# Attention wraps from PSUM, an earlier filter, routing operands in PSUM and two more subtracts on GpSimd

**Profile.** How to read it: one execution, slowest core, us unless ns; L and a number is a source line. 1 busy time by engine, 2 the same in 40 slices (tenths; PEclk the granted TensorE clock), 3 DMA queues, 4 the chain that set the end, 5 groups by cost and what they waited for, 6 DMA issues and landing times.

```text
span 152.4 us, 2311 instructions
## 1 busy us (share of the span) xinstructions
PE 126.8 (83%) x582; PEld 75.1 (49%) x583; DVE 108.3 (71%) x203; ACT 82.4 (54%) x114; POOL 83.1 (55%) x84
## 2 busy tenths in 40 slices
PE   0489981999999999989729928999999999998830
PEld 0473541455454444379323414567766577655520
DVE  0036579489999999978689935999999854545320
ACT  0477695949598200934799633866578323332300
POOL 6007799079998997799550563025665352222040
PEclk9999997589999999999555999999999999999998
DMA  3979999999995000000008033002201121100000
GB/s 103 337 186 322 391 410 412 409 407 413 409 410 215 2 0 0 0 2 4 0 0 278 0 83 76 15 0 71 58 15 64 41 69 42 38 34 21 16 34 4
DMA packets 10315, 20.55 MB, mean 135 GB/s; under 512 B 1469, under 2 KB 6624, under 8 KB 10304
## 3 DMA queue, kind: packets, MB, share of 16 engines
q1 hardware_dynamic: 8752, 17.86, 31.6%
q0 software_dynamic: 1056, 2.51, 5.8%
q10 hardware_dynamic: 496, 0.03, 0.2%
HBM read 18.26 MB, written 2.53 MB: 136 GB/s over the span
## 4 chain that ended last, share of the span: by engine, by line
DVE 32%; issue 23%; PE 20%; POOL 9%; DMA 5%; ACT 5%; DVEq 1%; POOLq 0%; SPq 0%; ACTq 0%
PE banks L917 7%; POOL out_dram L376 6%; DVE att L610 6%; DVE ring L601 6%; DVE ring L598 5%; POOL xcs L367 3%; DVE qT L545 3%; DMA xcs<-in_ctx_dram 3%; DMA xcs<-rows_dram,fetch 3%; PE banks L805 2%; PE banks L827 2%; DVE stats L551 2%; PE banks L852 2%; PE banks L828 1%; PE banks L829 1%
## 5 line engine op out<-in xcount | busy, mean ns | idle before, releaser
L917 PE MATMUL banks<-store_w,ring 128*128 x264 | 46.8, 327 | 2.8 <-DVE ring L724 1.1
L348 POOL TENSOR_TENSOR ring<-kT 128x440 f32 (+1 forms) x32 | 34.4, 1106 | 15.7 <-DVE kT L545 8.9
L917 PEld LDWEIGHTS banks<-store_w,ring 128*128 128x128 f16 x264 | 24.9, 98 | 19.3 <-issue 4.7
L454 ACT ACTIVATE store_w<-store_w 128x1024 f16<-128x1024 f32 x24 | 24.4, 1048 | 14.7 <-PE banks L829 14.7
L376 POOL DMA_INDIRECT out_dram<-ring,store x11 | 11.1, 1006 | 33.8 <-DVE ring L746 33.8
L459 ACT ACTIVATE store_w<-store_w x24 | 23.1, 1042 | 1.8 <-DMA store_w<-in_L_ffn_down_w_dram 1.8
L361 POOL TENSOR_TENSOR store_w<-store_w 128x1024 f16<-128x1024 f32 x10 | 21.1, 2135 | 4.2 <-ACT store_w L454 4.2
L367 POOL DMA_INDIRECT xcs<-rows_dram,fetch x11 | 13.9, 1264 | 11.2 <-DVE store L707 6.3
L827 PE MATMUL banks<-ring,store_w 128*128 128x416 f32 x32 | 16.1, 586 | 3.9 <-DVE ring L601 3.9
L610 DVE TENSOR_REDUCE att<-ring 128x1024 f32 (+1 forms) x16 | 19.2, 1203 | 0.0
L720 DVE TENSOR_TENSOR store_w<-store_w 128x1024 f16<-128x1024 f32 x14 | 17.0, 1217 | 0.0
(11 more groups left out here) (118 smaller groups left out, 146.5 us busy)
## 6 DMA issues: line engine op xcount, KB each, us to landing
store_w<-in_L_ffn_gate_w_dram SPq DMA_DIRECT2D x8, 512.0 KB, 13.9
store_w<-in_L_ffn_up_w_dram SPq DMA_DIRECT2D x8, 512.0 KB, 14.6
store_w<-in_L_ffn_down_w_dram SPq DMA_DIRECT2D x8, 512.0 KB, 15.1
store_w<-kpad_dram SPq DMA_DIRECT2D x4, 512.0 KB, 5.8
rows_dram<-ring SPq DMA_DIRECT2D x1, 1036.0 KB, 5.2
xcs<-in_ctx_dram SPq DMA_DIRECT2D x2, 512.0 KB, 4.8
xcs<-in_x_dram SPq DMA_DIRECT2D x2, 512.0 KB, 8.2
xcs<-rows_dram,fetch POOLq DMA_INDIRECT x11, 3.5
```

The source lines that it names most:

```text
L348: nc.gpsimd.tensor_tensor(kv[:, u, a].rearrange("p (r n) -> p r n", r=APART), strided(k, 0, [(B, APART), (1, SB)]), strided(k, LEFT * B, [ ...
L454: nc.scalar.activation(part(q, 0), whole(q), ACT.Copy).then_inc(high_made, 1)
L917: mm = nc.tensor.matmul(out, x_parts[:, x_low, k * P:k * P + P], w.rearrange("p o n -> p (o n)"), start=first, stop=(k == chunks - 1 and x ...
```

**Old kernel.**

| what | value |
|---|---|
| median of 3 runs | 153.57 us (152.48 to 154.55) |
| the profiled execution, its own time | 154.16 us |
| its span in the trace | 152.4 us |
| PE, PEld, DVE, ACT, POOL busy | 126.8, 75.1, 108.3, 82.4, 83.1 us |
| granted TensorE clock at 20 to 26, 26 to 34, 34 to 56 us (share of full) | 0.93, 0.63, 1.00 |
| granted TensorE clock at 65 to 76, 76 to 85, 104 to 152 us | 0.86, 0.60, 0.99 |
| starts of VectorE's L598 for heads 4, 5, 6 | 35.94, 38.26, 40.58 us |
| VectorE, 128x64 fp32 operations of the routing (L655, L674) | 225, 224 ns |

**Computes.**

```python
def _L0_xattn_ref(k, v, q, ssm_kernel, D, head_dim):
    kv = jnp.einsum('bhil,bhjl->bijhl', k_, v_)
    ...
    y = jnp.fft.irfft(kv_f * kernel_f, n=fft_size)[..., :L]     # causal convolution of each pair with the head's filter
    out = y + kv * D[None, None, None, :, None]
    out = jnp.einsum('bijhl,bhil->bjhl', out, q_)
...
def _L0_ffn_ref(hidden_states, router_w, gate_w, up_w, down_w):
    route = jax.nn.sigmoid(x @ router_w)
    max_ind = jnp.argmax(route, axis=1)
    for e in range(num_experts):
        h = jax.nn.silu(x @ gate_w[e]) * (x @ up_w[e])
        out = out + jnp.where((max_ind == e)[:, None], h @ down_w[e], 0.0)
    out = out * max_prob
...
x = x + jnp.tanh(g_xattn[0]) * _L0_xattn_ref(ctx, ctx, _layernorm(x), ssm_kernel, D, 8)
x = x + jnp.tanh(g_ffn[0]) * _L0_ffn_ref(_layernorm(x), router_w, gate_w, up_w, down_w)
# x, ctx: (8, 128, 256); 16 heads of 8 channels; 8 experts of width 512
```

**Modification.** The wrapped channels of q, and those of the first half batch of k, are copied by VectorE straight from the PSUM banks instead of from the SBUF tiles that ScalarE has just written. The padded filter is written to DRAM from SP's queue ahead of the loads of x; the router weights and gates go by that queue too. The layer norm's statistics are split, with the root's table loaded at the start, and GpSimd's pair products run without the wait for q. Operands of the routing operations (`enz`, `cand`, `place`, `top` and others) live in PSUM banks 3 and 4, two copies to `xrow` go to ScalarE, and the block compare is shortened. GpSimd does twelve of the low subtracts, all ahead of its gathers, instead of ten; VectorE does two fewer, and ScalarE makes two high parts earlier.

```diff
...
     assert KF * L == PIECE and H * L == AHEAD * PIECE
-    POOL_LOWS = 10
+    POOL_LOWS = 12
     EARLY = 12
...
         mv = [bank[7][:, 0:2 * B].rearrange("p (b s) -> p b s", b=B), mv_2[:, :, :]]
+        homes = [0]
+        def home(n):
+            homes[0] += n
+            return bank[3][:, homes[0] - n:homes[0]]
+        enz = home(B * E).rearrange("p (b e) -> p b e", b=B)
+        cand = home(B * E).rearrange("p (b e) -> p b e", b=B)
+        place = home(B * E).rearrange("p (b e) -> p b e", b=B)
+        top, row_in, blk_of, nblk, n_row = home(B), home(B), home(B), home(E), home(1)
+        k_thr_p, token_p = bank[4][:, 0:NBLK + 1], bank[4][:, NBLK + 1:NBLK + 1 + B]
...
+            sp.wait_ge(kpad_full, 2)
+            sp.wait_ge(kpad_zero, 1)
+            sp.dma_start(kpad_dram, kpad[:, :]).then_inc(kpad_out, 16)
             for i in range(2):
...
                              ).then_inc(x_in[i], 16)
+            sp.dma_start(wr[:, :, :], router_w.rearrange("(p k) e -> p k e", k=KD)).then_inc(wr_in, 16)
+            sp.dma_start(gates[:, 0:1], g_xattn.partition_broadcast(P)).then_inc(gates_in, 16)
+            sp.dma_start(gates[:, 1:2], g_ffn.partition_broadcast(P)).then_inc(gates_in, 16)
             sp.wait_ge(kpad_out, 16)
...
-            pool.wait_ge(kT_around, 4)
-            def pairs(t, us):
-                for u in us:
+            pool.wait_ge(kT_around, 6)
+            with pool.Fori(0, H // TR) as t:
+                for u in range(TR):
                     h = t * TR + u
...
-            pairs(0, range(TR // 2))
-            pool.wait_ge(q_made, 2 * Q_DVE)
-            pairs(0, range(TR // 2, TR))
-            with pool.Fori(1, H // TR) as t:
-                pairs(t, range(TR))
...
             act.dma_start(skip[:, :], conv_skip.rearrange("(h o) -> h o", o=1)).then_inc(conv_in, 16)
-            act.wait_ge(kpad_full, 2)
-            act.wait_ge(kpad_zero, 1)
-            act.dma_start(kpad_dram, kpad[:, :]).then_inc(kpad_out, 16)
-            act.dma_start(wr[:, :, :], router_w.rearrange("(p k) e -> p k e", k=KD)).then_inc(wr_in, 16)
-            act.dma_start(gates[:, 0:1], g_xattn.partition_broadcast(P)).then_inc(gates_in, 16)
-            act.dma_start(gates[:, 1:2], g_ffn.partition_broadcast(P)).then_inc(gates_in, 16)
+            act.wait_ge(consts_step, 5)
+            nc.scalar.activation(spare[:, :], eps[:, :], ACT.Sqrt)
             def copy_turned(src, dst, turned, made):
...
                                      ACT.Copy).then_inc(kT_around, 1)
-            act.wait_ge(consts_step, 5)
             for i in range(2):
...
+            high(HIGH_FIRST)
             for n in range(4):
+                if n == 2:
+                    high(HIGH_FIRST + 1)
                 act.wait_ge(x2_turned, n + 1)
...
                                      ACT.Copy).then_inc(x2T_made, 1)
-            high(HIGH_FIRST)
             root(1, 2, 0, B)
...
             nc.scalar.activation(enz[:, :, :], z[:, :, :], ACT.Exp, scale=-1.0).then_inc(enz_made, 1)
-            for q in range(HIGH_FIRST + 1, EARLY + 2):
+            nc.scalar.activation(xrow[:, :, MEAN], mv[1][:, :, 0], ACT.Copy).then_inc(row_stats, 1)
+            nc.scalar.activation(xrow[:, :, RSTD], rstd[:, 1, :], ACT.Copy).then_inc(row_stats, 1)
+            for q in range(HIGH_FIRST + 2, EARLY + 2):
                 high(q)
...
-            def around(dst, made, around_made, i):
-                dve.wait_ge(made, 2 * i + 2)
+            def around(src, dst, made, around_made, i):
+                n = (0, 2, 1, 3)[i]
+                a, b0 = n // 2, (n % 2) * half
+                turned = bank[src + n][:, :].rearrange("p (h d b) -> p h d b", d=D, b=half)
+                dve.wait_ge(made, i + 1)
                 for to, start, channels in WRAPS:
-                    nc.vector.tensor_copy(wrapped(dst, to, channels, i * half), wrapped(dst, start, channels, i * half)
+                    nc.vector.tensor_copy(dst[:, :, a, to:to + channels, b0:b0 + half],
+                                          turned[:, :, start - LEFT:start - LEFT + channels, :]
                                           ).then_inc(around_made, 1)
...
                 link(ins)
+            def moments(n, b0, b1):
                 for b in range(b0, b1):
...
-            def normalised(i):
+            def shifted(i):
                 b0, b1 = i * half, i * half + half
...
                                                ).then_inc(shift_made, 1)
-                for b in range(b0, b0 + Q_DVE):
+            def normalised(i):
+                dve.wait_ge(shift_made, i + 1)
+                for b in range(i * half, i * half + Q_DVE):
                     nc.vector.tensor_scalar(in_time_blocks(qn[:, b, :], True), in_time_blocks(xs[:, b, :]),
-                                            mv[0][:, b, 0:1], rstd[:, 0, b:b + 1],
-                                            ALU.subtract, ALU.mult).then_inc(q_made, 1)
+                                            rstd[:, 0, b:b + 1], shift[:, b:b + 1],
+                                            ALU.mult, ALU.add).then_inc(q_made, 1)
+            around(0, kT, kT_made, kT_around, 0)
+            around(0, kT, kT_made, kT_around, 1)
             dve.wait_ge(x_in[0], 16)
-            dve.wait_ge(kT_made, 3)
             statistics(0, xs, 0, half)
-            around(kT, kT_made, kT_around, 0)
+            moments(0, 0, half)
+            dve.wait_ge(x_in[1], 16)
+            statistics(0, xs, half, half + 2)
+            shifted(0)
+            statistics(0, xs, half + 2, B)
+            moments(0, half, B)
             normalised(0)
-            dve.wait_ge(x_in[1], 16)
-            statistics(0, xs, half, B)
+            shifted(1)
             normalised(1)
...
-            for i in range(2):
-                around(qT, qT_made, qT_around, i)
-            dve.wait_ge(qT_around, 4)
+            for i in range(4):
+                around(4, qT, qT_made, qT_around, i)
+            dve.wait_ge(qT_around, 8)
             Q, Y, LN = KEPT * B, 512, LB * DB
...
             statistics(1, xrow, 0, B)
+            moments(1, 0, B)
             inverse(1, 2, 0, B)
-            nc.vector.tensor_copy(xrow[:, :, MEAN], mv[1][:, :, 0])
-            nc.vector.tensor_copy(xrow[:, :, RSTD], rstd[:, 1, :])
...
                                     over_e(rstd[:, 1, :]), ALU.mult).then_inc(z_made, 1)
+            dve.wait_ge(consts_made, CONSTS)
+            nc.vector.tensor_copy(k_thr_p[:, :], k_thr[:, :]).then_inc(homes_made, 1)
+            nc.vector.tensor_copy(token_p[:, :], token[:, :]).then_inc(homes_made, 1)
+            dve.wait_ge(homes_made, 2)
+            dve.wait_ge(x2T_made, 4)
             dve.wait_ge(enz_made, 1)
-            dve.wait_ge(consts_made, CONSTS)
             link(nc.vector.tensor_scalar(enz[:, :, :], enz[:, :, :], 1.0, None, ALU.add))
...
             link(nc.vector.tensor_reduce(row_of[:, :], place[:, :, :], AX.X, ALU.add))
-            link(nc.vector.tensor_tensor(over[:, :, :], row_of[:, :].unsqueeze(2).to_broadcast([P, B, NBLK + 1]),
-                                         k_thr[:, :].unsqueeze(1).to_broadcast([P, B, NBLK + 1]), ALU.is_ge))
-            link(nc.vector.tensor_reduce(blk_of[:, :], over[:, :, 1:NBLK], AX.X, ALU.add))
+            link(nc.vector.tensor_tensor(over[:, :, :], row_of[:, :].unsqueeze(2).to_broadcast([P, B, NBLK - 1]),
+                                         k_thr_p[:, 1:NBLK].unsqueeze(1).to_broadcast([P, B, NBLK - 1]), ALU.is_ge))
+            link(nc.vector.tensor_reduce(blk_of[:, :], over[:, :, :], AX.X, ALU.add))
             link(nc.vector.scalar_tensor_tensor(out=row_in[:, :], in0=blk_of[:, :], scalar=-float(P), in1=row_of[:, :],
                                                 op0=ALU.mult, op1=ALU.add))
-            nc.vector.tensor_tensor(at_blk[:, :, 1, :], over[:, :, 0:NBLK], over[:, :, 1:NBLK + 1],
-                                    ALU.subtract).then_inc(spots_made, 1)
+            nc.vector.tensor_tensor(at_blk[:, :, 1, :], blk_of[:, :].unsqueeze(2).to_broadcast([P, B, NBLK]),
+                                    row_num[:, 0:NBLK].unsqueeze(1).to_broadcast([P, B, NBLK]),
+                                    ALU.is_equal).then_inc(spots_made, 1)
             nc.vector.tensor_tensor(at_row[:, :, :], row_in[:, :].unsqueeze(2).to_broadcast([P, B, P]),
...
             nc.vector.tensor_tensor(at_blk[:, :, 0, :], at_blk[:, :, 1, :],
-                                    token[:, :].unsqueeze(2).to_broadcast([P, B, NBLK]),
+                                    token_p[:, :].unsqueeze(2).to_broadcast([P, B, NBLK]),
                                     ALU.mult).then_inc(spots_made, 1)
...
             link(nc.vector.tensor_tensor(cmps[:, :, 1:E], startb[:, 1:E].unsqueeze(1).to_broadcast([P, NBLK, E - 1]),
-                                         k_thr[:, 0:NBLK].unsqueeze(2).to_broadcast([P, NBLK, E - 1]), ALU.is_le))
```

(22 more changed lines are left out.)

**Estimate beforehand.** The prediction took a chain of waits as the bound, three stretches of it touched and the expert stage's last 60 us keeping its work: 153.6 - 6.5 (start) - 2.7 (routing) - 0.5 (gathers), about 144 us; range 140.0 to 149.5.

**Effect.** Change in run time: -5.6%.

The changed kernel takes 145.26 us in the median of four runs (143.47 to 146.91), against 153.1 us (152.48 to 154.55) of the kernel before: a ratio of 0.944, with a 95% interval from 0.931 to 0.956. The ratios in this document leave out executions over 1.5% slower than the quickest of their kernel (here the one of 146.91 us), so they are not exactly the quotients of the medians. The profiled executions lie further apart than the medians: 143.47 us here (span 141.4 us), the quickest of its four, against 154.16 us before (span 152.4 us).

A forecast was written before the change was run, and what follows sets the result against it.

The forecast's parts named there:

- The wraps: Start: q's wrapped channels copied from PSUM beside ScalarE's copies, half as long each, instead of 4.75 us on VectorE; 4 us.
- TensorE's clock: Start, behind the copies: after 3.92 us idle, matmul pairs took 1.72 us instead of 0.86; some 2 us come back.
- The norm's chain: Start: 1.28 us table load leaves, second half's statistics overlap first root; about 1 us, against possible half if x lands later.
- The routing: Routing: one slow operation moved to ScalarE, the other's operands to PSUM; about 2.7 us gained.
- The compare: Routing: one-hot compare took 1.94 us where about 0.2 is usual; operands in PSUM give 1.7 us.
- the copy of the means: Routing: 8-column copy of 1.77 us moves to ScalarE; 1 us rather than 1.6, as the exponential's table load ends only then.
- The gathers: First gather took 2.01 us against 0.95 for later ones; VectorE's two subtracts beside it move to GpSimd; 0 to 1 us.
- The way to lose: GpSimd without pauses keeps VectorE's SBUF operations waiting at the start and delays gathers; end near 157 us; slower given 0.04.

**Why the prediction was right.**

The forecast was 144.0 us, faster, in a range from 140.0 to 149.5; the kernel takes 145.26 us instead of 153.1, a ratio of 0.944. The mechanism was right; several terms had the wrong size, and that they nearly cancelled was luck. The main cause of the gain is that VectorE no longer stands behind GpSimd. It shows in two places. Q's wrapped channels, copied from PSUM, let the heads start and end earlier: with that part alone the old kernel took 149.03 us instead of 153.48, and its heads ended 5.8 us earlier. Put back into SBUF in the changed kernel, the same copies cost only 2 us in the median (147.32 us instead of 145.26, with overlapping intervals), so by the medians the part is worth between 2 and 4.5 of the 7.8 us. The routing's operands in PSUM let GpSimd subtract without a pause beside the routing: with the operands back in SBUF the changed kernel took 149.81 us instead of 145.26 (the ratios to the old kernel, 0.957 to 0.983 and 0.931 to 0.956, do not overlap, by a narrow margin), and from the last head's reduction to the first block 25.6 us passed instead of 21.1.

- **The wraps.** Four copies of q's wrapped channels held VectorE 4.75 us, and the prediction took 4 us off. The step was right and its size too large: from ScalarE's last copy of q to the first multiply 3.9 us passed before and 1.1 us pass after, 2.8 us. In all five traces with the copies from PSUM it is 1.1 us, in the three with them in SBUF 3.1 to 3.9. That GpSimd held the copies up, not their shape, stands in the old kernel's own trace: one line (L545) makes the same copy for k, while GpSimd waits, and for q, while it multiplies. Groups of VectorE by form (count, busy us, mean ns, idle before):

```profile
L545 DVE COPY qT<-qT 128x512 f32<-128x512 f32 x2 | 2.5, 1266 | 2.1 <-ACT qT L417 2.1
...
L545 DVE COPY kT<-kT 128x512 f32<-128x512 f32 x1 | 0.4, 416 | 0.0
```

The 416 ns are the copy, the rest of 1266 is waiting; each of the four copies of q ends 0.2 to 0.3 us behind the end of a GpSimd product. From PSUM the eight half copies take 2.47 us from the first one's start to the last one's end beside a busy GpSimd, which for each element is slower than a copy within SBUF that nothing holds; but they are not held, and they run beside ScalarE's copies.

- **TensorE's clock.** The prediction gave 2 us for the low clock behind TensorE's pause. In the traces the heads, first multiply to last reduction, took 40.4 us before and take 37.7 after, 2.7 us; they take 37.7 in each of the five traces with the copies from PSUM. With q's wraps back in SBUF and the pause filled with idle matmuls they took 38.5 us at a granted clock of 1.00, and without the filler 40.5 us at 0.57 between 24 and 32 us: 2.0 us go with the clock, and what the other 0.7 are no run shows. The medians of these two kernels were the same, 147.15 and 147.32 us, so the term is shown in traces only.

- **The norm's chain.** The prediction took about 1 us off for the table load and the split statistics, and allowed half of one back for x. ScalarE's last copy of q ends 2.1 us earlier, about twice the term: the root takes place at 10.99 us instead of 13.26, and the second half's statistics no longer wait behind it. No run separates these parts, and the 2.1 us hold for quick executions only: the changed start stands in six traces, and ScalarE's last copy of q ends at 18.5 to 18.7 us in three of them and at 20.2 to 21.6 in the others, where TensorE's first idle matmuls (their result is not read) were slow (the last section). Against the 20.81 us before, that is from 0.6 us sooner to 0.8 us later.

- **The routing.** The prediction expected 2.7 us, and 2.7 us came from the last reduction to the one-hot, but not as it had priced them. The compare gave its 1.7 us. At z, the normalised logits, 1.1 us had been gained: the copy of the means (1.77 us) had left VectorE, and ScalarE's root came 0.9 us sooner, because a high part of the weights no longer stands ahead of it, which the prediction had missed; but z then waited 1.60 us for the logits. So the copy, priced at 1 us, gave next to nothing, and the root that nobody had counted took its place: the 2.7 us are right by luck. The logits' last matmuls took 2.72 us instead of 2.12, on a TensorE whose granted clock fell to 0.61 between 64 and 67 us and 0.50 from there to 72 (over these same matmuls it was 0.86 before and 0.66 after). And 0.8 us went back behind it: idle matmuls that take 5.47 us at the low clock sit ahead of the slots' matmul in TensorE's queue, and VectorE waits 0.90 us for it, a wait that the prediction did not have. The logits' last matmuls before; then, in the changed kernel, the same matmuls and the idle ones ahead of the slots' matmul; and its stretch from 64 to 67 us (its us, PE, PEld, DVE, ACT, POOL busy with counts, PEclk, DMA share, GB/s):

```profile
71.38 2.12 PE L868 MATMUL banks<-wrc,kT 128*128 128x8 f32 x16
```

```profile
63.83 2.72 PE L890 MATMUL banks<-wrc,kT 128*128 128x8 f32 x16
...
69.40 5.47 PE L816 MATMUL banks<-qT,ident 128*128 128x512 f32 x6
74.66 0.41 PE L915 MATMUL banks<-at_blk,at_row 128*128 128x30 f16 x8
```

```profile
64.00:67.00 3.00, 3.00 (x17) 2.89 (x17) 1.03 (x12) 2.16 (x4) 3.00 (x3) 0.61 0.02 5
```

- **What the place of the operands is worth.** The prediction priced it by the one compare that was slow before. With the operands back in SBUF and GpSimd subtracting without a pause, three operations of the chain with two inputs in SBUF take 1.82, 2.05 and 1.80 us instead of 0.22, and the chain from z to the one-hot 7.25 us instead of 2.16. So the part that the prediction valued at 1.7 us is what keeps the continuous subtracts from costing 5 us. The Trainium skill (SBUF — State Buffer, "Who interferes with whom") says that a VectorE instruction with two SBUF inputs contends with a GpSimd instruction that reads SBUF, that a copy or scalar operation contends with GpSimd in a two-port mode, and that on trn2 a reduction never does; whichever issues first has the shared ports for its whole instruction, and the other is blocked. The traces agree: each held operation ends 0.1 us behind the end of a GpSimd subtract, of which one follows another every 2.10 us, and reductions beside them take 0.22.

- **The gathers.** The prediction gave 0 to 1 us; the first block starts 1.2 us sooner behind the slots, and 0.9 of these are the two subtracts that left VectorE: put back, the first block starts 4.34 us behind the slots instead of 3.40, though in the median the kernel then took 146.04 us, which cannot be told from 145.26. GpSimd's two extra subtracts cost nothing: it is idle for 2.48 us ahead of the first gather.

- **The way to lose** that the prediction named, GpSimd without pauses keeping VectorE waiting, was real but small where it remained: VectorE's two scalar operations on x took 1.06 and 0.77 us beside GpSimd's products, and did not delay q: they ended at 13.85 and 14.94 us, and TensorE came to q's transposes only at 15.97.

The terms from the traces sum to 2.1 + 2.8 + 2.7 + 2.7 - 0.8 + 1.2 + 0.4 = 11 us, more than the 7.8 us between the medians: the profiled execution of the changed kernel was its quickest, 1.8 us under its median, and that of the old one took 1.1 us more than its median. The prediction's 9.6 us lies between, and that is luck in part: measured by these traces its wraps were 1.2 us too large, its norm's chain 1 us too small, the clock and the gathers 0.7 us each too small, and the 0.8 us that went back to the idle matmuls it did not have.

**To carry to other kernels.**

Where a small VectorE operation takes far more than its neighbours of the same size, look whether its end falls on the end of a GpSimd instruction; if so, one operand or the source in PSUM, or another engine, takes the wait away. Here each such wait was a little shorter than the GpSimd instruction that it waited for (1.80 to 2.05 us beside subtracts of 2.1). Price such a move by the GpSimd schedule that the change makes, not by the one in the old trace: filling GpSimd's pauses turns operations that were lucky into ones that wait. And when VectorE's chain gets shorter, look at what TensorE is left with: fillers sized for the slower chain, at a lower clock, can become what the chain waits for, as VectorE did here for 0.90 us.

**What the runs showed of the hardware that was not expected.**

With the routing's operands back in SBUF, two fp32 operations on 128x64 elements with both inputs in SBUF were held just as the compare with the bf16 result was (1.82 and 2.05 us). The add of a constant, with one input, was held for 2.08 us where the constants too were copied within SBUF, and took 0.32 without these copies, where it began 0.2 us ahead of a subtract's end.

TensorE's first six idle matmuls, at about 11 us, run quickly or slowly, by the execution: 2.82 us in all in four of the eight traces (0.59 us each but for the first), and 4.34 to 5.47 us in all in the others, with single ones up to 1.20 us; the trace of the kernel before is one of these (4.77 us). Groups of TensorE between 9 and 17 us (count, busy us, mean ns, idle before) in the run with the routing's operands in SBUF and no copies:

```profile
L814 PE MATMUL banks<-xcs,ident 128*128 128x512 f32 x6 | 5.5, 1085 | 0.0
```

In the changed kernel's trace the same six take 606 ns on average and 2.82 us in all. Both traces give a granted clock of 1.00 there, so the granted clock does not show it. In the run with the slow ones the first convolution starts at 16.46 us instead of 13.80, q's transposes wait behind it, and the first multiply starts at 22.68 us instead of 19.75. In the trace of before the slow matmuls hardly cost anything: q's second half was normalised only at 18.87 us, later than TensorE came free. Whether the changed kernel's own executions spread over 3.4 us for this reason is not shown, as only one of them has a trace.
